# Decoder layer: more banks for the up product, and the inner row's rounding and clamp moved into the next tile

### What does this kernel compute?

```python
def _act_quant(x):
    scale = 127.0 / jnp.clip(jnp.max(jnp.abs(x), axis=-1, keepdims=True), 1e-05)
    return jnp.clip(jnp.round(x * scale), -128.0, 127.0) / scale
def _bitlinear(x, w):          # w: ternary weights times one number
    return jnp.einsum('bsi,oi->bso', _act_quant(x), _weight_quant(w))
gate = jax.nn.silu(_bitlinear(x, w_gate))      # (.., 2048)
up = _bitlinear(x, w_up)                       # (.., 2048)
ffn = _bitlinear(gate * up, w_down)            # (.., 512)
x = _layernorm(x + ffn)
```

### Which lines change?

The up product gets four PSUM banks instead of two: chunk c of a tile has a bank of its own and waits for the gated product of chunk c of the tile before. ScalarE rounds the inner row of tile t-1 in slot t, behind SiLU 0 of tile t. VectorE clamps it in slot t behind gated product 1, and does the residual and statistics of tile t-3 behind gated product 2 instead of 0. The clamp of x comes right behind x's scale. The turn of the inner row (a DMA transpose) is now the first thing in SyncE's list of the next slot. Three counters are added on SyncE that nothing waits for.

```diff
-        GATE, UP, DOWN = (1, 2), (3, 4), (7, 0)
+        GATE, UP, DOWN = (1, 2), (3, 4, 5, 6), (7, 0)
...
-                slot(t, t, 0, *(0 <= t + ahead < TILES for ahead in (3, 2, 0, -2, -3)))
+                slot(t, t, 0, *(0 <= t + ahead < TILES for ahead in (3, 2, 0, -1, -2, -3)))
...
 @block.sync
-            def slot(t, n, i, load, prep, hid, down, fin):
-                early = isinstance(t, int) and t < 0
+            def slot(t, n, i, load, prep, hid, rest, down, fin):
+                if rest:
+                    turn_h(t - 1, n - 1, i)
                 if fin:
                     sp.wait_ge(aggregated.sem, aggregated.done(t - 3))
+                    sp.sem_inc(x2_freed, 1)
...
-                if hid:
-                    turn_h(t, n, i)
                 if prep:
                     turn_x(t + 2, n + 2, i)
...
 @block.tensor
-                    pe.wait_ge(used.sem, used.part(t, c - 1))
+                    pe.wait_ge(used.sem, used.part(t, c + 1 - len(banks)))
                     for d in range(ND):
-                        last = nc.tensor.matmul(psum[:, banks[c % 2], :], xqT[n % 2][:, d, :],
+                        last = nc.tensor.matmul(psum[:, banks[c % len(banks)], :], xqT[n % 2][:, d, :],
...
 @block.scalar
-            def slot(t, n, i, load, prep, hid, down, fin):
+            def slot(t, n, i, load, prep, hid, rest, down, fin):
                 for c in range(NC):
                     if hid:
                         silu(t, n, c)
-                if hid:
-                    round_hidden(t, n)
+                    if rest and c == 0:
+                        round_hidden(t - 1, n - 1)
                 if prep:
                     round_x(t + 2, n + 2)
...
 @block.vector
-            def slot(t, n, i, load, prep, hid, down, fin):
+            def slot(t, n, i, load, prep, hid, rest, down, fin):
                 for c in range(NC):
                     if hid:
                         gated(t, n, c)
-                    if fin and c == 0:
+                    if rest and c == 1:
+                        clamp_hidden(t - 1, n - 1, i)
+                    if fin and c == 2:
                         add_residual(t - 3, n - 3, i)
                 if hid:
                     scale_hidden(t, n)
                 if prep:
                     scale_x(t + 2, n + 2, i)
-                if hid:
-                    clamp_hidden(t, n, i)
-                if prep:
                     clamp_x(t + 2, n + 2, i)
```

More of the change, by code:

```diff
@@ L1278, in feed_forward @@
         hqT_landed = [sem(f"hqT_landed{n}") for n in range(2)]
-        x_turning, h_turning = sem("xq_turning"), sem("hq_turning")
+        x_turning, h_turning, x2_freed = sem("xq_turning"), sem("hq_turning"), sem("x2_freed")
         x_maxed = Steps(sem("x_magnitude"))
@@ L1321, in tiles @@
                 for u in range(U):
-                    slot(i * U + (FIRST + u), FIRST + u, i, True, True, True, True, True)
+                    slot(i * U + (FIRST + u), FIRST + u, i, True, True, True, True, True, True)
             for t in range(FIRST + U * turns, TILES + 3):
@@ L1331, in turn_x @@
                 sp.wait_ge(xq_ready.sem, xq_ready.done(t))
+                sp.sem_inc(x_turning, 1)
                 sp.wait_ge(up_made.sem, up_made.done_two_before(t))
@@ L1337, in turn_h @@
                 sp.wait_ge(down_made.sem, down_made.done_two_before(t))
+                sp.sem_inc(h_turning, 1)
                 sp.wait_ge(hq_ready.sem, hq_ready.done(t))
@@ L1497, in gated @@
                 part = hid[n % 2][:, c * CH:(c + 1) * CH]
-                nc.vector.scalar_tensor_tensor(out=part, in0=psum[:, UP[c % 2], :], scalar=undo[n % 2][:, 1:2],
+                nc.vector.scalar_tensor_tensor(out=part, in0=psum[:, UP[c], :], scalar=undo[n % 2][:, 1:2],
                                                in1=part, op0=ALU.mult, op1=ALU.mult).then_inc(hid_done.sem, 1)
```

### What did one profiled run look like?

The page is one execution under the profiler, slowest core; times in us unless marked ns, Lnnn a source line. Parts: engine busy times, 40 slices in busy tenths (PEclk is TensorE's granted clock), DMA queues, the critical chain, the costliest instruction groups (busy, mean ns, idle before and its releaser), DMA issues. The chain is left out here.

```text
span 1955.1 us, 29486 instructions
## 1 busy us (share of the span) xinstructions
PE 1755.9 (90%) x10337; PEld 772.4 (40%) x10366; DVE 1386.0 (71%) x1534; ACT 974.4 (50%) x1134; POOL 270.0 (14%) x324
## 2 busy tenths in 40 slices
PE   7888599999999999999869999999898779999997
PEld 5666422222222222222245544555555433333333
DVE  3877368788887888788634855855765568888885
ACT  1655377777787877777313222222222244444442
POOL 2220000000000000000022212221212102222223
PEclk9999799999999999999989999999999889999998
DMA  7564464150504324150111101101200134444443
GB/s 246 171 198 133 129 168 91 39 118 11 123 29 100 74 60 87 41 127 24 36 47 47 68 1 68 68 21 46 69 22 1 47 75 108 97 109 108 97 105 73
DMA packets 206105, 160.32 MB, mean 82 GB/s; under 512 B 97099, under 2 KB 170827, under 8 KB 206053
## 3 DMA queue, kind: packets, MB, share of 16 engines
q1 hardware_dynamic: 202213, 147.05, 28.6%
q0 software_dynamic: 3840, 12.59, 2.2%
HBM read 96.68 MB, written 41.94 MB: 71 GB/s over the span
## 5 line engine op out<-in xcount | busy, mean ns | idle before, releaser
L780 ACT ACTIVATE probs<-psum 128x1024 f32<-128x1024 f32 (+3 forms) x640 | 544.0, 895 | 173.0 <-PE psum L730 98.0
L801 DVE TENSOR_TENSOR probs<-probs,probs 128x2048 f32<-128x2048 f32 (+3 forms) x240 | 447.5, 1865 | 139.2 <-ACT probs L780 81.9
L727 PE MATMUL psum<-queryT,keyT 128*128 128x512 f16 (+3 forms) x1280 | 337.0, 352 | 37.9 <-ACT probs L780 21.5
L742 PE MATMUL psum<-probs,value 128*32 128x512 f32 (+3 forms) x2560 | 299.2, 541 | 0.0
L1373 PE MATMUL psum<-ternaryT,xqT 128*128 128x512 bf16 x1011 | 243.2, 385 | 34.7 <-DMA xqT<-xq 12.7
L727 PEld LDWEIGHTS psum<-queryT,keyT 128*128 128x128 f16 x1280 | 98.1, 97 | 404.7 <-ACT probs L780 273.5
L1373 PEld LDWEIGHTS psum<-ternaryT,xqT 128*128 128x128 bf16 x1024 | 93.9, 99 | 180.3 <-DVE hid L1498 43.2
L1216 DVE TENSOR_TENSOR soft<-psum,cap 128x1232 f32<-128x1232 f32 x32 | 46.1, 1441 | 136.7 <-PE psum L1089 135.4
L393 PE MATMUL psum<-w_vz,xT 128*128 128x296 f32 x512 | 134.0, 415 | 5.9 <-ACT xT L471 5.9
L1415 ACT ACTIVATE hid<-hid,hsc 128x2048 f32<-128x2048 f32 x32 | 64.1, 2003 | 138.9 <-DVE hsc L1474 138.9
L1126 ACT ACTIVATE softT<-psum 77x2048 f32<-77x2048 f32 x32 | 59.8, 1869 | 139.7 <-PE psum L1093 139.7
(11 more groups left out here) (113 smaller groups left out, 2083.7 us busy)
## 6 DMA issues: line engine op xcount, KB each, us to landing
keyT<-feat_d SPq DMA_DIRECT2D x128, 128.0 KB, 3.1
queryT<-feat_d SPq DMA_DIRECT2D x64, 256.0 KB, 4.5
xs<-in_x SPq DMA_DIRECT2D x8, 1024.0 KB, 6.5
v_d<-vs SPq DMA_DIRECT2D x32, 256.0 KB, 6.3
feat_d<-featT SPq DMA_DIRECT2D x8, 1024.0 KB, 4.4
value<-v_d SPq DMA_DIRECT2D x32, 256.0 KB, 4.9
ctxT_d<-ctxT SPq DMA_DIRECT2D x32, 256.0 KB, 2.4
tree_ctxT<-ctxT_d SPq DMA_DIRECT2D x8, 1024.0 KB, 5.2
```

The source lines that it names most:

```text
L727: last = nc.tensor.matmul(psum[:, h, q0:CH], keyT[:, kt // NT, h, (kt % NT) * P:(kt % NT + 1) * P], queryT[:, qc, h, q0:CH], start=True, s ...
L742: last = nc.tensor.matmul(psum[32 * h:32 * h + 32, NUM[qc % 2], q0:CH], value[:, kt // NT, kt % NT, 32 * h:32 * h + 32], p[:, h, q0:CH], s ...
L780: nc.scalar.activation(probs[g % 2][kt % NT][:, 2 * u:2 * u + 2, q0:CH], psum[:, 2 * u:2 * u + 2, q0:CH], ACT.Exp, scale=1.0 / DEPTH).then ...
L801: ins = nc.vector.tensor_tensor(p[0][:, :, q0:CH], p[0][:, :, q0:CH], p[t][:, :, q0:CH], ALU.add)
```

### What were the times without the change?

| | |
|---|---|
| time, median of 3 | 1957.91 us (1954.2 to 1958.17) |
| the profiled execution: its own time, and its span | 1956.9 us, 1955.1 us |
| busy share of the span: TensorE, VectorE, ScalarE | 90%, 71%, 50% |
| granted TensorE clock, mean of the span | 0.972 |
| first and last clamp of `hq` start at | 1582.5 us, 1935.3 us |
| 1830 to 1890 us: TensorE, VectorE, ScalarE busy | 57.08, 49.91, 27.17 of 60 us |
| the same stretch: granted clock | 1.00 |

### What was expected?

The prediction took a loop through VectorE and ScalarE to bound the feed-forward: 3.9 us plus about 8.8 to 8.9 make 12.7 to 12.8 a slot, about 29 times 1.3 gives +37 us, so 1995 us, range 1984 to 2003.

### Faster or slower?

Run time went up by 1.5%.

The changed kernel takes 1986.99 us (1985.94 to 1988.69) where the kernel before takes 1958.04 us: a ratio of 1.0152, 95% interval 1.0134 to 1.0170. It is slower by 29 us.

The account below looks back on a forecast made before the run.

Parts of the forecast that it names:

- The main cause: Feed-forward: the new order ties VectorE and ScalarE into one longer loop, 12.7 to 12.8 us a slot, 1.3 more than now.
- The waits that the change removes: Feed-forward, VectorE: the 1.05 us wait ahead of the inner row's clamp and 0.55 us for the last up product go.
- the price of a slot: Feed-forward, per tile of 128 rows: 12.7 to 12.8 us instead of 11.45; about 29 times 1.3 us makes +37 us.
- The way through ScalarE: Feed-forward: from VectorE's last reciprocal through x's rounding, SiLU 0, the inner row's rounding and SiLU 1 to gated product 1, 3.9 us.
- VectorE's share of the loop: Feed-forward: VectorE's work from gated product 1 to the next last reciprocal, including the moved clamp, about 8.8 to 8.9 us.
- The way to the other side: Feed-forward: inner row's SiLU and rounding run clear of x's rounding; VectorE's list takes 10.65 us, kernel about 1933; faster: 0.06.

### Why was the prediction right, and where its sum was off?

It forecast slower, 1995 us in a range of 1984 to 2003; measured were 1987 us against 1958.

- *The main cause, as forecast.* ScalarE was given the 2 us rounding of the previous inner row between SiLU 0 and SiLU 1, behind the rounding of x, which can't start before VectorE's last reciprocal of a slot. So from that reciprocal to gated product 1 it takes 3.83 us through ScalarE (forecast 3.9), in which VectorE has only 1.2 us of work, a clamp of x and one product, and it idles for 0.88 and 1.72 us. From gated product 1 back to that reciprocal VectorE needs 8.61 us, so the loop through both engines takes 12.44 us a slot, and it is this loop that makes the kernel slower. With ScalarE's order alone put back the kernel took 1961 us instead of 1987. With the rounding moved behind SiLU 1, which takes one product of 0.66 us out of the loop, it took 1968 us. The Trainium skill, "PSUM — Partial Sum Buffer", section "Engine vs sequencer instructions", calls the queues of ScalarE and VectorE strict FIFO. The trace agrees: the rounding could have started at 1728.96 us by its data and started at 1731.20, behind two others.
- *The waits that the change removes* were read rightly: of the kernel before, VectorE's 1.05 us ahead of the inner row's clamp and the 0.55 us for the last up product are both gone. The second was a wait for a bank: with four banks and nothing else changed the kernel took 1936 us against 1957, 0.64 us less in each slot. In the new orders this gain is hidden, as TensorE waits for ScalarE there: with two banks and the new orders the kernel took 1986 us, like the 1987 with four. The Trainium skill, "Perfetto Trace Analysis", section "Matmuls", wants independent groups of matmuls rotated through different banks; these runs agree where the product waits for a bank (-21 us) and show no gain where it doesn't.
- *The step that was mis-sized: the price of a slot* (the stretch from one tile of 128 rows to the next). Forecast were 12.7 to 12.8 us instead of 11.45, 1.3 us for 29 slots, +37 us. Measured over 28 slots were 12.49 instead of 11.35, 1.14 us, +32 us. The way through ScalarE took 3.83 us and not 3.9 (starts 0.63, 0.57 and 1.89 us apart, where 0.62, 0.62 and 1.91 were taken). VectorE's share of the loop, from gated product 1 to its last reciprocal, was 8.61 us in most slots, not 8.85. The forecast took one slot as it stood: there 0.94 us lay between the last product and the reduction of the inner row, in most slots 0.79, and one product ahead of a wait counted with its whole 0.75 us where the next work otherwise starts after 0.66. The 11.45 us were that one slot's too; the mean is 11.35.
- *What the sum left out: the first two slots.* It took them as good as any other. They became shorter, 10.76 us each instead of 12.37 and 11.84, which gave back 2.7 us. In part that is luck: TensorE's granted clock was 0.86 in both of them before and 1.00 after. With the last slot and the part behind it (1.4 us less), and with 2.1 us that the feed-forward began later behind stages with the same code, the spans differ by 29.9 us.
- *What the forecast did not tell apart*: it priced the loop as one thing. Put in one after the other, four banks took the kernel from 1957 to 1936 us, VectorE's order with the late turn of the inner row from there to 1961, and ScalarE's order to 1987. So the orders cost 51 us, half of it by VectorE and half by ScalarE, and the banks' 21 us, which are real only under the old orders, make up for most of VectorE's half. VectorE's half (0.84 us a slot) is the clamp of the inner row: it filled a stretch in which VectorE waits for ScalarE anyway, and moved out of it, it adds 1.14 us and gives back 0.29.
- *The way to the other side*, ScalarE's rounding of the inner row clear of x's rounding with a wait of only 0.8 us for x and a kernel of 1933 us, came about by half: the wait for x was 0.88 us, but the rounding of the inner row stood behind x's, and SiLU 1 behind both kept VectorE waiting for another 1.72. Even with ScalarE's old order the wait for x was 1.7 us, since the 2 us rounding stands ahead of x's.

### What carries over to other kernels?

Where two engines with fixed lists hand work to each other more than once a slot, walk the closed chain through both lists: here the slot was that loop (8.61 and 3.83 us), though from 1650 to 1890 us VectorE was busy for 77% of the time and ScalarE for 40%. Before a long operation is moved ahead of a short one, look at whose turn the short one is: a 2 us rounding that nobody needs soon cost 0.94 us a slot because a 0.7 us SiLU stood behind it. An operation that fills a wait costs nothing where it stands: the clamp, moved out, cost its whole 1.14 us and got 0.29 back. And try the parts of a change by themselves, since here one part alone made the kernel 1.0% faster while the whole made it 1.5% slower.

### What did the runs show of the hardware that was not expected?

The length of the first two slots goes with TensorE's clock. Of the twelve first and second slots of the six kernels, the eight with a granted clock of 1.00 took 10.10 to 10.76 us, and the four with 0.73 to 0.86 took 11.84 to 12.47: both slots of the kernel before, and the second one with ScalarE's order put back and with the rounding behind SiLU 1. The kernels differ in their orders too, but the changed one and the one with four banks alone have no slow slot, and the kernel before has two. From 1580 to 1600 us the granted clock was 0.83 of full speed before and 1.00 after, so part of the stretch ran at 1.2 GHz before and all of it at 2.4 GHz after. Ahead of the first tile's products in it stood an idle time of TensorE of 3.39 us before and 2.52 us after. A tile's gate and up products, 32 matmuls (one has no record), then took 9.07 us without a pause before, and 7.82 us with a pause of 0.57 us in them after (1584.90 to 1592.72). TensorE's timelines, before and then after:

```profile
1583.67 9.07 PE L1373 MATMUL psum<-ternaryT,xqT 128*128 128x512 bf16 x31 [3.39 <-ACT hid L1404]
```

```profile
1584.90 1.90 PE L1375 MATMUL psum<-ternaryT,xqT 128*128 128x512 bf16 x8 [2.52 <-ACT hid L1406]
1587.37 5.35 PE L1375 MATMUL psum<-ternaryT,xqT 128*128 128x512 bf16 x24 [0.57 <-ACT hid L1406]
```

It is not the idle time alone: with four banks and nothing else the same 3.39 us stood there and the granted clock was 1.00. So, by estimate, some 3 us of the difference between two of these kernels can come from the clock at the start of the stage (24.2 us for the first two slots of the kernel before, 20.9 with four banks alone); what decides it in each was not tried. Each profile is of one execution. The 13 of the kernel before spread from 1953.1 to 1960.4 us, the quickest five at a mean granted clock of 0.973 and the slowest two at 0.967 and 0.969.

Of the two levels, the last down product of the kernel before shows the slow one, behind 4.44 us of idle time (granted 0.50 from 1942 to 1946 us): its weight loads follow each other at 0.43 us (TensorE's weight loads, 1941.80 to 1942.23), where 16 matmuls at 1.00 take 3.45 us from start to start (1710.43 to 1713.88 in the kernel after), 0.216 each.

```profile
1941.80 0.15 PEld L1381 LDWEIGHTS psum<-ternaryT,hqT 128*128 128x128 bf16 x1 [0.27 <-issue]
1942.23 0.15 PEld L1381 LDWEIGHTS psum<-ternaryT,hqT 128*128 128x128 bf16 x1 [0.28 <-issue]
```

The Trainium skill, "TensorE: Matmul & The Clock Gate", section "Wait — 56ns, not 53.3ns?", gives 426.7 and 215.7 ns from start to start for 512 columns at the two levels; both agree with these rows.
